# Two-stage feed-forward and expert kernel: rstd on VectorE, x turned by TensorE for the first two chunks, x and weights loaded in another order, eight expert output tiles

### What is the reference?

```python
xn = layernorm(x)                                   # x: [32768, 1024] f32
# router (H = 512) and 6 experts (F = 1536), top 2
h = xn @ r1_w + r1_b
h = gelu(layernorm(h) * ln_g + ln_b)
p = softmax((h @ r2_w + r2_b) / temp + route_bias)
top_v, top_i = top_k(p, 2); probs = scatter(top_v, top_i)
hh = einsum('nd,edf->enf', xn, W1) + b1             # W1: [6, 1024, 1536]
act = where(even expert, gelu(hh), silu(hh))
moe = einsum('ne,end->nd', probs, einsum('enf,efd->end', act, W2) + b2)
# dense feed-forward, inner size 4096
ffn = relu(xn @ fW1 + fb1) @ fW2 + fb2
out = x + moe + ffn
```

### Which lines change?

- x of chunk 1 is turned by TensorE, as that of chunk 0 was, and evicted by ScalarE; chunk 0's first three up steps are done in halves of 256 tokens.
- rstd of chunks 1 to 7 and of the router is worked out on VectorE: a first guess from the exponent bits and three Newton steps.
- The first two x tiles of a chunk are loaded in the down pass before (`prefetch_x`); the residual loads follow the turns.
- The casts go in 96 pieces of 1536 columns, one at each fourth up step and at each down half.
- The host lays the dense weights out in groups of four, so that a row of a load is 8 KB of f32 in place of 4 KB.
- Output tiles: eight in place of four. Parameters of a block are fetched two blocks ahead.

```diff
-    dF1 = nc.dram_tensor("fW1", [NF, 128, 1024], F32, kind="ExternalInput")
-    dF2 = nc.dram_tensor("fW2", [NF, 128, 1024], F32, kind="ExternalInput")
+    dF1 = nc.dram_tensor("fW1", [8, 128, 4096], F32, kind="ExternalInput")
+    dF2 = nc.dram_tensor("fW2", [8, 128, 4096], F32, kind="ExternalInput")
...
         def obv(q):
-            b = xin if q % 4 < 2 else yb
-            return b[:, (q % 2) * D:(q % 2 + 1) * D]
+            i = q % 8
+            if i < 4:
+                b = xin if i < 2 else yb
+                return b[:, (i % 2) * D:(i % 2 + 1) * D]
+            return big[:, E_OUT + (i - 4) * 2048:E_OUT + (i - 3) * 2048].bitcast(F32)
+
+        def xn0(g):
+            o = O_H + (24 + 2 * g) * 512 if g < 4 else O_X1 + (g - 4) * 1024
+            return big[:, o:o + D]
...
+            def turn_x(g):
+                t.wait_ge(v_xn, g + 1)
+                ps = PB[3 + g % 4][:, :].bitcast(BF16)
+                for k in range(KD):
+                    mm = t.transpose(ps[:, k * 128:(k + 1) * 128], xn0(g)[:, k * 128:(k + 1) * 128], idB[:, 0:128])
+                mm.then_inc(s_px, 1)
+
+            def xt_ready(c):
+                if c < 2:
+                    t.wait_ge(a_pe, 4 * (c + 1))
+                else:
+                    t.wait_ge(d_xt, 64 * (c - 1))
...
+            def up_begin():
+                turn_x(0)
+                turn_x(1)
+                t.wait_ge(a_pe, 2)
+                for f in range(3):
+                    if f % 2 == 0:
+                        t.wait_ge(d_w1[f // 2], 16)
+                    up_part(f, 0)
+                turn_x(2)
+                turn_x(3)
+                t.wait_ge(a_pe, 4)
+                for f in range(3):
+                    up_part(f, 1).then_inc(s_up, 1)
...
@@ down_first
                         t.wait_ge(a_h, NF)
+                        t.wait_ge(a_pe, 8)
...
@@ down
                 for j in range(8):
                     if r < NCH:
                         if j == 0:
-                            router_h(r, 0)
-                            router_h(r, 1)
-                        if j == 1:
-                            router_h(r, 2)
-                            router_h(r, 3)
-                        if j == 5:
+                            for i in range(4):
+                                router_h(r, i)
+                        if j == 4:
                             logits(r)
                         if j == 7:
                             ranks(r)
                     hn = 8 * c + j
+                    t.wait_ge(v_y, dn_free(hn))
                     if j == 0:
-                        t.wait_ge(a_h, NF * (c + 1))
-                    t.wait_ge(v_y, dn_free(hn))
+                        t.wait_ge(a_h, NF * c + 28)
                     for f in range(NF):
+                        if j == 0 and f >= 28:
+                            t.wait_ge(a_h, NF * c + f + 1)
                         mm = down_mm(hn, j // 2, j % 2, f)
                     mm.then_inc(s_dn, 1)
...
@@ pe, main
-            t.wait_ge(d_c, 64)
-            for i in range(4):
-                t.wait_ge(v_xn, i + 1)
-                src = O_H + (24 + 2 * i) * 512
-                ps = PB[3 + i][:, :].bitcast(BF16)
-                for k in range(KD):
-                    mm = t.transpose(ps[:, k * 128:(k + 1) * 128], big[:, src + k * 128:src + (k + 1) * 128],
-                                     idB[:, 0:128])
-                mm.then_inc(s_px, 1)
+            t.wait_ge(d_id, 16)
+            up_begin()
             up(0)
+            for i in range(4, 8):
+                turn_x(i)
             down_first()
...
@@ act
-            def r_rstd(r):
-                a.wait_ge(v_ve2, 4 * (r + 1))
-                if r:
-                    a.wait_ge(v_af, 4 * r)
-                a.activation(rs2[:, :], ve2[:, :], AF.Ln).then_inc(a_st, 1)
-                steps[0] += 1
-                a.wait_ge(a_st, steps[0])
-                a.activation(rs2[:, :], rs2[:, :], AF.Exp, scale=-0.5).then_inc(a_r2, 1)
...
@@ act, up
-                    if c + 1 < NCH and f >= first and (f - first) % 4 == 0 and (f - first) // 4 < 4:
-                        x_rstd(4 * (c + 1) + (f - first) // 4)
+                    if c == 0:
+                        if f == 8:
+                            a.dma_start(rep[:, :], dRep[:, :]).then_inc(d_rp, 16)
+                            a.dma_start(idF[:, :], dIdF[:, :]).then_inc(d_if, 16)
...
             for c in range(NCH):
                 up(c)
                 if c == 0:
-                    r_rstd(0)
+                    for i in range(4, 8):
+                        x_evict(i)
                     r_gelu(0)
                     r_exp(0)
-                    r_rstd(1)
                     r_gelu(1)
                 elif c + 1 < NCH:
-                    r_rstd(c + 1)
                     r_gelu(c + 1)
                     r_exp(c + 1)
...
@@ dve
+            def rsqrt(dst, tmp, arg, var, done):
+                v.tensor_scalar(arg, var, LN_EPS, None, op0=ALU.add).then_inc(v_st, 1)
+                v.wait_ge(v_st, nxt())
+                v.tensor_scalar(dst.bitcast(I32), arg.bitcast(I32), -0.5, RSQRT_SEED,
+                                op0=ALU.mult, op1=ALU.add).then_inc(v_st, 1)
+                v.wait_ge(v_st, nxt())
+                for k in range(3):
+                    v.tensor_mul(tmp, dst, dst).then_inc(v_st, 1)
+                    v.wait_ge(v_st, nxt())
+                    v.scalar_tensor_tensor(tmp, tmp, -0.5, arg, op0=ALU.mult, op1=ALU.mult).then_inc(v_st, 1)
+                    v.wait_ge(v_st, nxt())
+                    if k < 2:
+                        v.scalar_tensor_tensor(dst, tmp, 1.5, dst, op0=ALU.add, op1=ALU.mult).then_inc(v_st, 1)
+                        v.wait_ge(v_st, nxt())
+                v.scalar_tensor_tensor(dst, tmp, 1.5, dst, op0=ALU.add, op1=ALU.mult).then_inc(done, 1)
+
+            def x_rsqrt(r, h):
+                i = 2 * h
+                rsqrt(rs[:, i:i + 2], rt[:, 0:2], ve[:, i:i + 2], mv[:, 2 * i + 1:2 * i + 4:2], v_rs)
...
-            def first_pass_x(r, only=None):
+            def first_pass_x(r, halves=(0, 1)):
                 b = 4 * r
-                x_stats(b)
-                x_stats(b + 1)
-                x_norm(b)
-                x_stats(b + 2)
-                x_norm(b + 1)
-                x_stats(b + 3)
-                x_norm(b + 2)
-                x_norm(b + 3)
+                for h in halves:
+                    x_stats(b + 2 * h)
+                    x_stats(b + 2 * h + 1)
+                    x_rsqrt(r, h)
+                    x_norm(b + 2 * h)
+                    x_norm(b + 2 * h + 1)
...
             def e_b2(b, i):
                 q = 2 * b + i
-                if b >= 2:
-                    v.wait_ge(g_sc[i], 16 * (b - 1))
+                if b >= 4:
+                    v.wait_ge(g_sc[i], 16 * (b - 3))
                 if q == 2:
                     v.wait_ge(d_y[0], 256)
                 if q == 3:
                     v.wait_ge(d_y[1], 256)
+                if q == 4:
+                    v.wait_ge(s_dn, 8 * NCH)
...
@@ dve, main
-                slots(c)
-                res_add(4 * c)
-                res_add(4 * c + 1)
+                    first_pass_x(2, (0,))
+                    slots(1)
+                    first_pass_x(2, (1,))
+                else:
+                    slots(c)
+                    if r < NCH:
+                        first_pass_x(r)
                 if r < NCH:
-                    first_pass_x(r)
-                    h_evict(r, 0)
-                    h_evict(r, 1)
-                    y_evict(8 * c)
-                    h_evict(r, 2)
-                    h_evict(r, 3)
+                    for i in range(4):
+                        h_evict(r, i)
                     affine(r, 0)
                     affine(r, 1)
-                    y_evict(8 * c + 1)
+                    res_add(4 * c)
+                    y_evict(8 * c)
                     affine(r, 2)
                     affine(r, 3)
+                    y_evict(8 * c + 1)
+                    res_add(4 * c + 1)
                     y_evict(8 * c + 2)
+                    y_evict(8 * c + 3)
                     res_add(4 * c + 2)
-                    y_evict(8 * c + 3)
+                    shift_logits(r)
                     y_evict(8 * c + 4)
+                    top2(r)
                     res_add(4 * c + 3)
-                    shift_logits(r)
-                    top2(r)
                     y_evict(8 * c + 5)
                     y_evict(8 * c + 6)
                     y_evict(8 * c + 7)
                 else:
...
             for b in range(1, NB):
-                if b + 1 < NB:
-                    e_bias(b + 1)
                 e_b2(b - 1, 0)
+                e_b2(b - 1, 1)
                 e_out(b - 1, 0)
-                e_b2(b - 1, 1)
                 e_out(b - 1, 1)
                 e_add(b, 0)
                 e_out(b - 1, 2)
+                if b + 1 < NB:
```

(195 more changed lines are left out.)

34 lines of the change are left out of this document (16 added, 18 removed).

### What does the profiler show before the change?

One profiled execution on the slowest core, in us unless ns is written; L12 is line 12 of the kernel. 1 busy time (PEld: TensorE's weight loads), 2 busy tenths in 40 slices (PEclk: granted clock), 3 DMA queues, 4 the chain that ended last, 5 costly groups with the idle time before them and its releaser, 6 DMA issues.

```text
span 2080.3 us, 27036 instructions; the slowest of 8 cores (2055.6 to 2080.3 us)
## 1 busy us (share of the span) xinstructions
PE 1781.3 (86%) x9858; PEld 966.0 (46%) x9858; DVE 565.9 (27%) x1207; ACT 713.7 (34%) x1323; POOL 398.2 (19%) x374
## 2 busy tenths in 40 slices
PE   5559577969799799796999999989988988979987
PEld 2224233424344344342444467655655655647554
DVE  2115223214124232241331122322222322222222
ACT  2111131121131221311313075644555644545553
POOL 3001010100100101001012033433333333334322
PEclk9769788989899899898999999999999999989999
DMA  9991675774845757656552766687586687776854
GB/s 196 176 167 15 112 59 99 129 105 101 121 93 122 127 104 119 117 116 107 102 115 78 233 166 117 139 163 164 112 173 160 135 164 160 165 167 116 198 137 61
DMA packets 191458, 270.92 MB, mean 130 GB/s; under 512 B 142000, under 2 KB 142384, under 8 KB 186320
## 3 DMA queue, kind: packets, MB, share of 16 engines
q0 software_dynamic: 47056, 178.23, 44.7%
q1 hardware_dynamic: 143696, 89.94, 22.1%
q10 hardware_dynamic: 576, 1.02, 0.2%
HBM read 418.47 MB, written 102.24 MB: 250 GB/s over the span
## 4 chain that ended last, share of the span: by engine, by line
PE 55%; DMA 31%; issue 5%; DVE 5%; SPq 1%; ACT 1%; POOL 1%; DVEq 0%; POOLq 0%; ACTq 0%
PE ps L306 20%; DMA xin<-x 11%; PE ps L300 11%; PE ps L400 10%; PE ps L383 10%; DMA big<-prm,reps 5%; DMA y<-yb,reps 4%; DMA y<-xin,reps 3%; PE ps L249 2%; DMA big<-xn 2%; DMA reps<-prm,reps 2%; DMA y<-yb 2%; SPq L929 1%; DVE bst L534 1%; DMA reps<-repin 1%
## 5 line engine op out<-in xcount | busy, mean ns | idle before, releaser
L300 PE MATMUL ps<-big 128*128 128x512 bf16 x2048 | 477.7, 398 | 170.8 <-ACT big L472 159.4
L400 PE MATMUL ps<-big 128*128 128x512 bf16 x1776 | 412.8, 393 | 73.0 <-DVE xin L783 37.3
L306 PE MATMUL ps<-big 128*128 128x512 bf16 x2048 | 446.3, 379 | 1.0 <-ACT big L472 1.0
L300 PEld LDWEIGHTS ps<-big 128*128 128x128 bf16 x2048 | 206.9, 102 | 439.2 <-issue 219.8
L383 PE MATMUL ps<-big 128*128 128x256 bf16 x3552 | 395.5, 273 | 3.6 <-ACT big L492 3.6
L383 PEld LDWEIGHTS ps<-big 128*128 128x128 bf16 x3552 | 348.3, 98 | 52.6 <-issue 3.8
L492 ACT ACTIVATE big<-ps,bb,big 128x256 bf16<-128x256 f32 x576 | 280.6, 574 | 262.1 <-PE ps L383 261.0
L400 PEld LDWEIGHTS ps<-big 128*128 128x128 bf16 x1776 | 177.7, 101 | 294.6 <-issue 109.4
L306 PEld LDWEIGHTS ps<-big 128*128 128x128 bf16 x2048 | 199.2, 98 | 239.6 <-issue 1.5
L472 ACT ACTIVATE big<-ps,csts 128x512 bf16<-128x512 f32 x256 | 172.6, 685 | 332.8 <-PE ps L300 332.5
L492 ACT ACTIVATE big<-ps,bb,reps 128x256 bf16<-128x256 f32 x312 | 151.9, 574 | 114.8 <-PE ps L383 113.9
(11 more groups left out here) (109 smaller groups left out, 663.3 us busy)
## 6 DMA issues: line engine op xcount, KB each, us to landing
ws<-eW POOLq DMA_DIRECT2D x24, 1536.0 KB, 15.5
yb<-x SPq DMA_DIRECT2D x34, 512.0 KB, 6.4
y<-yb SPq DMA_DIRECT2D x32, 512.0 KB, 4.0
xin<-x SPq DMA_DIRECT2D x30, 512.0 KB, 9.4
big<-fW POOLq DMA_DIRECT2D x14, 1024.0 KB, 83.5
xs<-xn SPq DMA_DIRECT2D x28, 256.0 KB, 2.4
big<-fW POOLq DMA_DIRECT2D x4, 512.0 KB, 52.4
xs<-big SPq DMA_DIRECT2D x5, 256.0 KB, 8.8
```

The lines of the kernel that those rows point to most:

```text
L300: mm = t.matmul(UPB[n % 3][:, :], big[:, O_W1 + f * 1024 + k * 128:O_W1 + f * 1024 + (k + 1) * 128], big[:, xo + k * 512:xo + (k + 1) * 51 ...
L306: return t.matmul(dn_bank(hn)[:, :], big[:, O_H + f * 512 + i * 128:O_H + f * 512 + (i + 1) * 128], big[:, O_W2 + f * 1024 + h * 512:O_W2 ...
L400: mm = t.matmul(ED[h][:, :], big[:, h0 + f * 256 + i * 128:h0 + f * 256 + (i + 1) * 128], big[:, w + f * 1024 + h * 512:w + f * 1024 + (h ...
```

### How long did it take before?

| | |
|---|---|
| time, median of 3 | 2049.95 us (2048.61 to 2065.57) |
| profiled execution, slowest core, span | 2080.3 us (cores: 2055.6 to 2080.3) |
| TensorE busy | 1781.3 us, 86% |
| VectorE, ScalarE, GpSimd busy | 565.9, 713.7, 398.2 us |
| mean DMA rate of the core | 130 GB/s |
| granted TensorE clock by core | 0.930 to 0.941 |

### Faster or slower?

Run time went down by 3.2%.

| | before | after |
|---|---|---|
| time, median | 2056.89 us (2048.61 to 2065.57, 4 runs) | 1996.49 us (1980.18 to 2001.94, 4 runs) |
| ratio to before | | 0.968 [0.962, 0.975] |
| the same kernel again, on another chip | 2078.95 to 2096.13 | 1992.29 and 1993.71, ratio 0.954 [0.947, 0.962] |
| span of the profiled execution | 2080.3 us | 1978.6 us |
| start of the expert part, span less that start (means of 8 cores) | 1187, 881 us | 1119, 834 us |

The account below looks back on a forecast made before the run. Between 219 and 1024 us the kernel was taken to wait for TensorE's input, with ScalarE's Relus behind an rstd needing x. Gains of 40, 45, 70 and 70 us, total 225 to 245 from 2050, gave 1812 us, range 1770 to 1870.

Parts of the forecast that it names:

- 40 us in chunk 0: Chunk 0: the up-pass stall and some more goes, the down pass then waits for W2; 40 us of about 60 gained.
- 45 in chunk 1: Chunk 1: its up pass takes 105 us where five later ones need about 55; minus 45 us.
- 70 in chunks 2 to 6: Chunks 2 to 6: stops of 16 to 18 us each go, less 3 each for the x turn; minus 70 us.
- 70 in the expert part: Expert part: eight output tiles and parameters two blocks ahead take most of the 37.3 + 35.6 us waits; minus 70 us.
- That TensorE stood in the up passes because ScalarE hung on rstd: Up passes: ScalarE's Relus queue behind an rstd that hangs on a load of x; 159.4 us lost.
- That the waits for output tiles (72.9 us) would go: Expert part: TensorE waits 37.3 + 35.6 us for two output tiles, behind scatters; the change should take most of it.
- wait for W2: Down pass of chunk 0: DMA engines full until about 155 us, so it waits for W2; 40 of about 60 us credited.
- Less 3 each: Chunks 2 to 6: x turn by DMA will at times not end inside a 55 us up pass; 3 us off each.
- 16 to 18: Chunks 2 to 6: us to be won in each, before 3 each is taken off.
- The forecast's own other side: Chunks: x's store, turn and reload outlast the up pass, router waits as before; about 2060 us; within 1% 0.02, slower 0.01.
- Its other half: Expert part, same other side: smaller casts and earlier scatters slow the weights by as much as its tiles give.

### Why was the prediction wrong?

The forecast was 1812 us, 238 under before. Its four gains were 40 us in chunk 0, 45 in chunk 1, 70 in chunks 2 to 6 and 70 in the expert part; that is 225, and the other 13 stand on no term. Measured were 1996 us, outside its range. Faster was right, the size was a quarter. The two traces that are compared first, before and after on the first chip, lie 102 us apart where the times lie 60 apart, so they flatter the change. On another chip two kernels ran that differ mainly in the chunk part: before with only the expert part of the change, and the whole change with one gather of the expert part moved. They are called the pair on one chip below; between them the expert part starts 23 us sooner (1186 to 1163 us, means of eight cores).

**What was right.** That TensorE stood in the up passes because ScalarE hung on rstd, and would stop doing so: that wait went from 159.4 to 5.1 us on the slowest cores. That the waits for output tiles (72.9 us) would go: they did. Chunk 0 gave 32 us in place of 40 (27 in the pair on one chip), but in part by luck: TensorE's first matmul comes 9 us sooner (10.9 us in place of 20.2), which the forecast didn't price. And its down pass didn't wait for W2, as forecast, but 22.7 us at the logits for the router's turned rows, whose turn took 26.7 us.

**The step that failed.** "Less 3 each, because the x turn by DMA now has to end inside a 55 us up pass and will at times not." On the slowest core it never did. In chunks 2 to 6 TensorE waits 7.6 to 13.5 us behind each up pass for turned x, 9.3 on average, and 1.4 to 2.6 more for the router's turned rows at the logits. The gain per chunk is 4.8 us (136.4 to 131.6), 24 us in place of 70. In chunk 1, for which the forecast took nothing off, the wait is 35 us, and the gain is 2 us in place of 45. These two terms miss 89 us. In the pair on one chip, as means of eight cores, they miss all: chunks 2 to 6 take 135.6 us each with either chunk part, and chunk 1 takes 173.4 us in place of 168.3, so 120 us are missed. A smaller misreading: the stops to be won in chunks 2 to 6 were 12.8 to 18.6 us, 16.0 on average, not 16 to 18.

**The main cause.** Taking rstd off ScalarE didn't remove the wait for x, it moved it from the Relus to the router. x goes through the same DMA engines as the casts of the expert weights: eight casts of 384 KB are issued in every up pass, and the DMA engines are 93% busy in it (chunk 2). The first two x tiles of a chunk are loaded early, but the fourth is asked for 20 to 28 us into the pass and takes 15.6 to 32.6 us to its first use; in chunk 1 it is the turns of the third and fourth tile that take 21.9 and 18.3 us. With all casts taken out of the chunks the same load takes 7.5 to 11.1 us, and the waits for turned x fall from 81.7 to 8.5 us. On the same chip, as means of eight cores, chunks 2 to 6 then take 120.8 us in place of 135.6, and chunk 1 takes 138.8 in place of 173.4: 109 of the 120 us missed are casts. (By the slowest cores of the first chip's trace and of this run it is 55 of the 89.) Without casts chunks 2 to 6 would have given 74 us, the 70 that were forecast. The Trainium skill, "DMA: Bandwidth & Descriptors", section "Issuing engines are not separate DMA queues", says that DMAs of the scalar, sync and gpsimd engines run on the same 16 DMA engines and interleave. By that rule, the trace agrees: GpSimd's casts and SyncE's load of x are issued by different engines, and the load takes up to 32.6 us beside the casts and at most 11.1 without them.

**Not the cause.** The one buffer of the turn: with a second buffer for the normalized tiles, so that no tile waited for the turn of the one before it, the waits were 89 us in place of 98 on the same chip (means of eight cores), and the time was the same (ratio 0.957, as with only a gather moved there; the changed kernel has 0.954 and 0.968 on two other chips). That run doesn't rule out that the load of the fourth tile is asked for too late: it still stood behind the issue of the second turn, which now took 7.96 us.

**Nor is it only where the casts stand.** With all of them in the down passes the waits for x were 9.0 us, but the logits waited 134.9 us and the kernel was slower, 0.975 of before against 0.954. The DMA engines are busy 0.65 to 0.70 of chunk 2 in either form; in both that were tried, casts put off a transfer that TensorE needs soon.

**The expert part.** 70 us were forecast; alone it gave about 60 (2018.75 to 2045.84 us, ratio 0.970 [0.957, 0.984]; 822 us in place of 881 as the mean of eight cores), and in the first chip's two traces it is 47 us shorter. The term was slightly large for a reason that wasn't seen: the gather of x now stands in GpSimd's list behind an add to y, and with weights loading its turn takes up to 35 us; TensorE waits up to 43.2 us in all for it. With the gather ahead of the add again that wait was 13.8 us and the expert part 18 us shorter on average than in a run with the changed order on the same chip, but the kernel's time was the same: it is the slowest of eight cores, and these spread by 50 us and more, by when each leaves the chunk part.

**The side that was named and underrated.** The forecast's own other side said that x's store, turn and reload behind 16 casts a chunk could outlast the up pass, so that a chunk waits at the router as long as before. It had that mechanism right, for chunks 1 to 6, and 0.03 of the chances. Its other half, an expert part that wins nothing (2060 us in all), was wrong. What should have moved the forecast to it was to read in chunk 2 before that the last up step ended at 474.4 us, and the router's first matmul still waited for turned x:

```profile
475.78 3.61 PE L249 MATMUL ps<-r1buf,big 128*128 128x512 bf16 x16 [1.35 <-DMA big<-xn]
```

In chunks 3 to 6 it didn't wait, but the last turn was issued only 3.3 to 5.0 us before it, and a turn took 3.1 us at best. So the x path filled the pass, stop included: the stop on ScalarE hid a second one of nearly its length.

**Open.** Whether the casts cost so much because they are now cut small. The kernel before issued the same bytes in an up pass as two casts, and in its chunk 2 the third and fourth tile loaded fast between them, behind one slow load of the first two:

```profile
441.14 4.02 DMA xin<-x
...
449.95 4.81 DMA xin<-x
```

The old cut with the new chunk part wasn't tried, and neither was an earlier load of the third and fourth tile. Open too is what makes ScalarE stand in the up passes. With the casts last, TensorE waits 39.1 us for it on core 6; the stops lie in the same microseconds as GpSimd's eight scatters of slots. All cores run these scatters, though, and the stops show mostly on one die (cores 0 to 3 or 4 to 7) at a time: 13 to 41 us on cores 4 to 7 and 2.0 to 2.7 on cores 0 to 3 with the casts last, 20 to 42 us on cores 0 to 3 and 1.3 to 2.6 on cores 4 to 7 with the casts in the down passes. So the scatters alone don't explain them. Nor does taking the casts out: in the changed kernel's trace on the first chip cores 4 to 7 have them too, 18 to 33 us. What is left of chunk 1, 138.8 us without casts against the 124 that the forecast comes to, wasn't followed up.

### What carries over to other kernels?

When a stop is taken off an engine, ask what else ends at the same moment: if the data that released it reach their last user just in time, only the slack between the two is won. Price a transfer by what it takes in the stretch where it will run, beside everything else that is in flight there, and look which of the loads comes last, not first. Moving bulk transfers to another pass helps only if nothing short that TensorE waits for lives there. Compare stretches within one chip and over all cores: here one pair of traces showed a gain of 24 us in five chunks that the pair on one chip doesn't have.

### What did the runs show of the hardware that wasn't expected?

- A load of one x tile (512 KB) took 15.6 to 32.6 us to its first use behind casts and 7.5 to 11.1 us without them (fourth tile, chunks 2 to 6, slowest cores); a turn of a 256 KB tile took 3.1 to 5.9 us in chunk 2, 14.3 us in chunk 4, 18.3 and 21.9 us in chunk 1, and up to 37.7 us while expert weights loaded.
- The 80 cast pieces of 384 KB in chunks 2 to 6, nearly all that the software queue moved there, took 37.5% of the 16 engines in 658 us; as an estimate from these, a piece takes 3.1 us of all of them.
- Right behind a stop of TensorE its granted clock is lower: 0.70 to 0.84 in the 32 router matmuls of chunks 1 to 4, which took 8.4 to 10.0 us after stops of 8.4 to 35 us, against 1.00 and 7.07 us with no stop, so a stop costs 1.3 to 2.9 us more than its length.
- ScalarE stood without a semaphore that the trace could name for 9.35 us at a time (chunk 2, core 6, casts last), beside eight small indirect DMAs of GpSimd; core 0 of the same execution ran the same eight without such a stop.
